# First attention of a two-layer block: 256-column products as three float32r passes, one key/value ring, POOL multiplies by the inverse sums

**Profiler page.** How to read it: one execution, slowest core, us unless ns; L and a number is a source line. 1 busy time by engine, 2 the same in 40 slices (tenths; PEclk the granted TensorE clock), 3 DMA queues, 4 the chain that set the end, 5 groups by cost and what they waited for, 6 DMA issues and landing times.

```text
span 473.7 us, 8069 instructions
## 1 busy us (share of the span) xinstructions
PE 452.1 (95%) x2934; PEld 386.8 (82%) x2934; DVE 287.5 (61%) x851; ACT 212.6 (45%) x554; POOL 59.9 (13%) x94
## 2 busy tenths in 40 slices
PE   2999999899999999999999989999998999999997
PEld 2788888698998989898989779999986755658897
DVE  5646564667676766667666555667789953545111
ACT  3454730356566566566555777233253052232000
POOL 3050000000000000000000000011345269600000
PEclk9999999999999999999999999999999999999999
DMA  6900510101000010100000000000499369910011
GB/s 202 237 28 1 178 64 26 45 1 41 5 20 27 1 46 1 46 1 0 2 1 1 1 1 1 1 1 0 172 301 292 94 166 291 309 29 2 0 46 44
DMA packets 40439, 32.32 MB, mean 68 GB/s; under 512 B 6432, under 2 KB 38864, under 8 KB 40400
## 3 DMA queue, kind: packets, MB, share of 16 engines
q1 hardware_dynamic: 40400, 31.80, 24.0%
HBM read 30.75 MB, written 1.05 MB: 67 GB/s over the span
## 4 chain that ended last, share of the span: by engine, by line
PE 87%; ACT 5%; DVE 4%; issue 3%; DMA 1%; POOL 0%; ACTq 0%; DVEq 0%
PE bank L796 16%; PE bank L797 15%; PE bank L798 15%; PE bank L964 5%; PE bank L946 5%; PE bank L1178 4%; PE bank L953 4%; PE bank L1109 3%; PE bank L965 3%; PE bank L945 2%; PE bank L1150 2%; PE bank L1217 2%; PE bank L1216 2%; PE bank L1214 1%; PE bank L1170 1%
## 5 line engine op out<-in xcount | busy, mean ns | idle before, releaser
L628 ACT ACTIVATE arena<-arena,nmax 128x128 f32<-128x128 f32 x64 | 25.7, 402 | 77.7 <-DVE nmax L1381 77.4
L796 PE MATMUL bank<-XTl,WA 128*128 128x512 f32 x128 | 53.9, 421 | 3.0 <-POOL WA L487 1.8
L798 PE MATMUL bank<-XTh,WA 128*128 128x512 f32 x128 | 51.2, 400 | 0.0
L797 PE MATMUL bank<-XTh,WA 128*128 128x512 f32 x128 | 51.1, 399 | 0.0
L504 POOL TENSOR_TENSOR arena<-arena 128x256 f32<-128x256 f32 x20 | 16.6, 855 | 266.1 <-ACT arena L691 247.2
L1370 DVE COPY arena<-bank 128x512 f32<-128x512 f32 x32 | 22.1, 691 | 30.7 <-PE bank L798 30.7
L964 PE MATMUL bank<-arena 128*128 128x256 f32 x128 | 39.6, 391 | 1.1 <-ACT arena L637 1.1
L1367 DVE TENSOR_SCALAR arena<-bank,VC 128x512 f32<-128x512 f32 x32 | 23.8, 748 | 24.9 <-PE bank L798 24.9
L796 PE MATMUL bank<-WA,XTh 128*128 128x256 f32 x128 | 38.3, 299 | 0.0
L946 PE MATMUL bank<-arena 128*128 128x256 f32 x128 | 38.2, 381 | 0.0
L797 PE MATMUL bank<-WA,XTl 128*128 128x256 f32 x128 | 35.8, 280 | 0.0
(11 more groups left out here) (288 smaller groups left out, 1189.6 us busy)
## 6 DMA issues: line engine op xcount, KB each, us to landing
arena<-in_L_ffn_Wg SPq DMA_DIRECT2D x6, 704.0 KB, 8.5
arena<-in_L_ffn_Wu SPq DMA_DIRECT2D x6, 704.0 KB, 10.1
arena<-in_L_ffn_Wd SPq DMA_DIRECT2D x6, 512.0 KB, 8.3
arena<-in_L_attn_Wq SPq DMA_DIRECT2D x4, 512.0 KB, 6.9
arena<-in_L_attn_Wk SPq DMA_DIRECT2D x8, 256.0 KB, 2.6
arena<-in_L_attn_Wv SPq DMA_DIRECT2D x8, 256.0 KB, 3.2
arena<-in_L_attn_Wo SPq DMA_DIRECT2D x1, 2048.0 KB, 9.4
arena<-in_L_ffn_Wd SPq DMA_DIRECT2D x6, 192.0 KB, 7.7
```

Of the source, the lines that this page charges most:

```text
L628: nc.scalar.activation(Pb[i][:, 0:128], Pb[i][:, 0:128], ACT.Exp, bias=nmax[:, i, 0:1], scale=-1.0, accum_out=psumr[:, i, 0:1])
L796: pe.matmul(dst, wh, xl, start=start, stop=False)
L797: pe.matmul(dst, wl, xh, start=False, stop=False)
L798: return pe.matmul(dst, wh, xh, start=False, stop=stop)
```

**Starting point.**

| what | value |
|---|---|
| time, median of 3 runs (lowest to highest) | 476.18 us (475.53 to 476.19) |
| profiled execution: its own time, its span | 475.46 us, 473.7 us |
| granted TensorE clock | 1.000 |
| busy share of the span: PE, PEld, DVE, ACT, POOL | 95%, 82%, 61%, 45%, 13% |
| chain that ended last: PE, ACT, DVE | 87%, 5%, 4% |
| L1379, L1381 DVE maxima of 128 and 256 columns, mean | 286, 420 ns |
| L1389, L1390 DVE multiplications of 128 and 256 columns, mean | 288, 348 ns |
| L1367, L1370 DVE copies of a key or a value block, mean | 748, 691 ns |

**Task.**

```python
x = L0_attn_x                               # (4, 256, 256), float32
xn = _layernorm(x)
x = x + _L0_attn_ref(xn, ...) + _L0_ffn_ref(xn, ...)   # layer 0
xn = _layernorm(x)
x = x + _L1_attn_ref(xn, ...) + _L1_ffn_ref(xn, ...)   # layer 1
return x

def _L0_attn_ref(x, Wq, bq, Wk, bk, Wv, bv, Wo, bo):
    b, t, _ = x.shape                       # 4, 256
    h, dh = (16, 128)
    scale = 1.0 / np.sqrt(dh)
    q = (x @ Wq + bq).reshape(b, h, t, dh)
    k = (x @ Wk + bk).reshape(b, t, h, dh).transpose(0, 2, 3, 1)
    v = (x @ Wv + bv).reshape(b, t, h, dh).transpose(0, 2, 1, 3)
    logits = jnp.einsum('bhtd,bhds->bhts', q, k) * scale
    mask = jnp.triu(jnp.full((t, t), -jnp.inf), k=1)
    weights = jax.nn.softmax(logits + mask, axis=-1)
    out = jnp.einsum('bhts,bhsd->bhtd', weights, v)
    out = out.transpose(0, 2, 1, 3).reshape(b, t, h * dh)
    return out @ Wo + bo
```

**Modification.**

- The 256-column products of scores and heads become three float32r passes over high and low parts; the 128-column ones stay float32, with operands in tiles of their own (`KP`, `VP`, `PTP`). DVE makes the low part of the transposed probabilities (`t_low`), POOL both parts of the queries (`query_parts`), ACT the high and DVE the low part of keys, DVE both of values.
- Keys and values have one ring instead of two; blocks are projected 6 units ahead instead of 11, in another order (`FILL`), and each unit waits for its own block.
- POOL multiplies by the inverse sums, in one instruction of 384 columns.
- The parts of the output weights are made in other units, their low parts one unit after the high ones. Key/value weights are split in two halves in two units. The output weights are loaded later, and the first output products are moved to units 58 to 63.
- The first scores are issued after 5 blocks instead of 11. The scaled expert rows (`WXA`) and one tile of split heads (`OSX`) lie elsewhere.

```diff
-WO_AT = [16, 19, 22, 26, 53, 55, 57, 59]
-O_AT = {56: 0, 58: 2, 62: 1}
+WO_AT = [22, 23, 30, 31, 58, 59, 61, 62]
+O_AT = {58: 0, 60: 2, 62: 1}
+FILL = (0, 1, 2, 4, 5, 6, 3, 7)
+KC = {f: i + 1 for i, f in enumerate(FILL)}
-AHEAD = 11
+AHEAD = 6
...
# POOL
+            def query_parts(u):
+                _, _, b, h = unit(u)
+                q = QO[:, h, b, 128:256]
+                if u >= 3:
+                    pool.wait_ge(s_S, u - 2)
+                pool.tensor_copy(QH[:, u % 3], q).then_inc(s_q1, 1)
+                pool.wait_ge(s_q1, u + 1)
+                pool.tensor_tensor(QL[:, u % 3], q, QH[:, u % 3].bitcast(F32), ALU.subtract).then_inc(s_qh, 1)
+
+            def normalise(u):
+                i = u % 3
+                pool.wait_ge(s_ri, u + 1)
+                pr = Pb[i].rearrange("p (k n) -> p k n", k=3)
+                r = rinv[:, i].rearrange("p a k -> p (a k)")[:, 1:4]
+                pool.tensor_tensor(pr, pr, r[:, :, None].to_broadcast([P, 3, P]), ALU.mult).then_inc(s_p, 1)
+
+            for u in range(4):
+                query_parts(u)
+            normalise(0)
+            query_parts(4)
+            normalise(1)
+            for u in range(UNITS):
+                if u + 5 < UNITS:
+                    query_parts(u + 5)
+                if u + 2 < UNITS:
+                    normalise(u + 2)
...
# ACT
+            def key_high(n):
+                p, f = n // 8, FILL[n % 8]
+                if f >= 4:
+                    return
+                hh, half = f // 2, f % 2
+                act.wait_ge(s_kf, n + 1)
+                if p >= 1:
+                    act.wait_ge(s_S, 8 * (p - 1) + 4 * hh + 2 * half + 2)
+                nc.scalar.activation(KH[:, hh, 512 * half:512 * half + 512], pb[6 + n % 2][:], ACT.Identity,
+                                     bias=VC[:, 16 + 2 * p + hh:17 + 2 * p + hh]).then_inc(s_kh, 1)
...
             def t_copy(u):
-                nc.scalar.activation(PTb[:, u % 2], pb[2 + u % 2][:, 0:384], ACT.Copy).then_inc(s_Tc, 1)
+                nc.scalar.activation(PTH[:, u % 2], pb[2 + u % 2][:, 0:256], ACT.Copy)
+                nc.scalar.activation(PTP[:, u % 2], pb[2 + u % 2][:, 256:384], ACT.Copy).then_inc(s_Tc, 1)
...
             for u in range(UNITS):
-                if u >= 1:
-                    o_copy(u - 1)
+                if u + 1 < UNITS:
+                    t_copy(u + 1)
                 if u + 3 < UNITS:
                     exps(u + 3)
-                if u + 1 < UNITS:
-                    t_copy(u + 1)
+                o_copy(u)
+                if u + AHEAD < UNITS:
+                    key_high(u + AHEAD)
...
-                if u % 8 == 5 and u // 8 + 3 < PAIRS:
-                    act.wait_ge(s_kv, 32 * (u // 8 + 4))
-                    w_high(4 + u // 8 + 3, KVR.rearrange("p a c n -> p (a c n)"))
-            o_copy(UNITS - 1)
+                if u % 8 in (2, 3) and u // 8 + 2 < PAIRS:
+                    w_high_part(4 + u // 8 + 2, u % 8 - 2)
...
# TensorE
             def scores(u):
                 p, hh, b, h = unit(u)
-                if u % 8 == 0:
-                    pe.wait_ge(s_kc, 8 * p + 4)
+                pe.wait_ge(s_kc, 8 * p + KC[2 * hh + b // 2])
+                pe.wait_ge(s_qh, u + 1)
                 if u >= 2:
                     pe.wait_ge(s_m, u - 1)
-                s, k = pb[u % 2], KT[:, p % 2, hh]
-                pe.matmul(s[:, 0:128], QO[:, h, b, 0:128], k[:, T * b:T * b + 128], start=True, stop=True)
-                pe.matmul(s[:, 128:384], QO[:, h, b, 128:256], k[:, T * b:T * b + 256], start=True, stop=True).then_inc(s_S, 1)
+                s, i = pb[u % 2], u % 3
+                pe.matmul(s[:, 0:128], QO[:, h, b, 0:128], KP[:, hh, b], start=True, stop=True)
+                mm3(s[:, 128:384], QH[:, i], QL[:, i], KH[:, hh, T * b:T * b + T], KL[:, hh, T * b:T * b + T],
+                    True, True).then_inc(s_S, 1)
...
             def heads(u):
-                pe.wait_ge(s_Tc, u + 1)
-                if u % 8 == 0:
-                    pe.wait_ge(s_kc, 8 * p + 8)
+                pe.wait_ge(s_Tl, u + 1)
+                if hh == 0:
+                    pe.wait_ge(s_kc, 8 * p + KC[4 + b])
...
-                o = pb[4 + u % 2][:, 0:256]
-                pe.matmul(o, V[:, p % 2, 2 * b, P * hh:P * hh + P], PTb[:, u % 2, 0:256], start=True, stop=False)
-                pe.matmul(o[:, 128:256], V[:, p % 2, 2 * b + 1, P * hh:P * hh + P], PTb[:, u % 2, 256:384],
-                          start=False, stop=True).then_inc(s_O, 1)
+                o, i, ds = pb[4 + u % 2][:, 0:256], u % 2, slice(P * hh, P * hh + P)
+                mm3(o, VH[:, b, ds], VL[:, b, ds], PTH[:, i], PTL[:, i], True, False)
+                pe.matmul(o[:, 128:256], VP[:, b, ds], PTP[:, i], start=False, stop=True).then_inc(s_O, 1)
...
-            FIRST_OUT = {54: lambda: out_small(0, 0), 55: lambda: out_small(0, 1),
...
+            FIRST_OUT = {58: lambda: (out_small(0, 0), out_small(0, 1)), 59: lambda: (out_small(1, 0), out_small(1, 1)),
+                         60: lambda: out_heads(0, 0), 61: lambda: out_heads(0, 1),
+                         62: lambda: out_heads(2, 0), 63: lambda: out_heads(2, 1)}
...
-                if n == 3:
+                if n == 4:
                     experts_turn(0)
-                if n == 5:
-                    experts_turn(1)
-            pe.wait_ge(s_wxa, NT)
-            pe.wait_ge(s_wxc, 4)
-            scores(0)
-            scores(1)
+                    scores(0)
+                    scores(1)
+            experts_turn(1)
             scores(2)
             turn(0)
+            pe.wait_ge(s_wxc, 4)
...
# DVE
             def fill_copy(n):
...
                 if f < 4:
...
+                    dve.wait_ge(s_kh, 4 * p + (0, 1, 2, 3)[f] + 1)
+                    nc.vector.tensor_scalar(KP[:, hh, 2 * half:2 * half + 2], bank[:].rearrange("p (b s n) -> p b s n", b=2, s=2)[:, :, 0],
+                                            bias, None, ALU.add)
+                    nc.vector.scalar_tensor_tensor(out=KL[:, hh, ts], in0=bank[:], scalar=bias, in1=KH[:, hh, ts].bitcast(F32),
+                                                   op0=ALU.add, op1=ALU.subtract).then_inc(s_kc, 1)
                 else:
...
+                    nc.vector.tensor_copy(VH[:, b], bank[:, 0:256]).then_inc(s_vh, 1)
+                    nc.vector.tensor_copy(VP[:, b], bank[:, 256:512])
+                    dve.wait_ge(s_vh, 4 * p + b + 1)
+                    nc.vector.tensor_tensor(VL[:, b], bank[:, 0:256], VH[:, b].bitcast(F32), ALU.subtract).then_inc(s_kc, 1)
...
-            def normalise(u):
+            def inverse_sums(u):
...
-                nc.vector.reciprocal(rinv[:, i], psumr[:, i]).then_inc(s_ri, 1)
-                dve.wait_ge(s_ri, u + 1)
-                nc.vector.tensor_scalar(Pb[i][:, 0:128], Pb[i][:, 0:128], rinv[:, i, 0:1], None, ALU.mult)
-                nc.vector.tensor_scalar(Pb[i][:, 128:384], Pb[i][:, 128:384], rinv[:, i, 1:2], None, ALU.mult).then_inc(s_p, 1)
+                nc.vector.reciprocal(rinv[:, i], psumr[:, i, :, None].to_broadcast([P, 2, 2])).then_inc(s_ri, 1)
+
+            def t_low(u):
+                dve.wait_ge(s_Tc, u + 1)
+                nc.vector.tensor_tensor(PTL[:, u % 2], pb[2 + u % 2][:, 0:256], PTH[:, u % 2].bitcast(F32), ALU.subtract).then_inc(s_Tl, 1)
...
             for u in range(UNITS):
+                if u + 2 < UNITS:
+                    inverse_sums(u + 2)
                 if u + 3 < UNITS:
                     max_of(u + 3)
-                if u + 2 < UNITS:
-                    normalise(u + 2)
...
+                if u + 1 < UNITS:
+                    t_low(u + 1)
+                if u + AHEAD - 1 < UNITS:
+                    fill_copy(u + AHEAD - 1)
...
+                if u % 8 in (4, 5) and u // 8 + 2 < PAIRS:
+                    w_low_part(4 + u // 8 + 2, u % 8 - 4)
```

More of the change, by code:

```diff
@@ L102, in program @@
         KTf = region(20480, 4096)
-        KT = KTf.rearrange("p (a h n) -> p a h n", a=2, h=2)
+        KP = region(20480, 1024).rearrange("p (h b n) -> p h b n", h=2, b=B)
+        KH, KL = (nc.alloc_sbuf_tensor_at(f"K{i}", [P, 2, N], FR, offset=at0 + 4 * (21504 + 2048 * i)) for i in range(2))
         XN = KTf[:, 0:2048].rearrange("p (j d) -> p j d", j=NT)
-        WXA = KTf[:, 2048:4096].rearrange("p (j d) -> p j d", j=NT)
+        WXA = [region(16384 + D * j, D) for j in range(NT)]
         Vf = region(24576, 4096)
-        V = Vf.rearrange("p (a j n) -> p a j n", a=2, j=NT)
+        VH, VL = (nc.alloc_sbuf_tensor_at(f"V{i}", [P, B, 2 * DH], FR, offset=at0 + 4 * (25600 + 1024 * i)) for i in range(2))
+        VP = region(27648, 1024).rearrange("p (b n) -> p b n", b=B)
         stW = Vf[:, 0:512].rearrange("p (o i) -> p o i", o=2)
@@ L118, in program @@
         Pb = [region(28672, 384), region(29056, 384), region(32768, 384)]
-        PTb = region(29440, 768).rearrange("p (i n) -> p i n", i=2)
```

(148 more changed lines are left out.)

3 lines of the change are left out of this document (removed).

**Outcome.** New time over old: 0.9633, so faster.

| | before | after |
|---|---|---|
| time, median (lowest to highest) | 476.19 us (475.53 to 476.34) | 458.47 us (458.18 to 458.78) |
| profiled execution: its own time, its span | 475.46, 473.7 us | 458.18, 456.4 us |
| busy share: PE, PEld, DVE, ACT, POOL | 95, 82, 61, 45, 13% | 96, 85, 66, 52, 35% |

The ratio is 0.9633, with a 95% interval of 0.9618 to 0.9647: the kernel became 17.7 us faster, where 9.2 us were forecast and 464 us was the lower end of the range.

What follows compares the result with a forecast made beforehand. The prediction took TensorE's matmul pipe as the bound: 476.2 us, less 11.5 for shorter passes, plus 3.0 for stalls and a slower start, less 1.0 in the last units, gave 466.7 us; it predicted 467.0 us, between 464.0 and 473.0.

Steps and rivals of the forecast that it cites:

- the first mechanism: 256-column products of scores and heads: three float32r passes hold TensorE's pipe some 0.34 us, against 0.44 us for one float32 product.
- The pipe is never idle there: TensorE, 200 to 250 us: busy all 50.00 us, so the whole 11.5 us saved over 64 units is on the path.
- the last units 1 us: Last units: TensorE has filler up to unit 63, which gives back about 1 us.
- its sum of 466.7 us: Whole kernel: 476.2 - 11.5 + 3.0 - 1.0 = 466.7 us.
- the 1.5 us for stalls: Loop: 1.5 us taken off the gain for stalls where weight splits fall and for float32/float32r changes.
- 11.5 us forecast: Scores and heads: about 0.18 us saved per unit, 11.5 us over 64 units.
- a gain of 0.09 us for each converted product: Scores and heads: each of a unit's two converted products gives back about 0.09 us.
- The estimate of 2.5 us of DVE per unit: DVE: about 2.5 us of work in a unit of 2.86 us, which fits with little room where weight splits fall.
- POOL's 1.7 to 2 us: POOL: multiplying 384 columns and splitting the queries takes some 1.7 to 2 us per unit, which fits.
- the way to slower that the prediction named: DVE comes to 3.1 us or more and sets the unit; time about 480 us; chance of any slower result 0.11.
- A start slower by 1.5 us: Start: 1.5 us lost, as the first softmax chain has only one block of projection and one turn beside it.

**Why the prediction was wrong about the size.**

The kernel went from 476.2 to 458.5 us. The direction and the first mechanism were right; the forecast of 467.0 us held about half of the gain, and most of what it missed is one term: the waits of TensorE that the new order removed.

- **The main cause, in two halves.** Three float32r passes in place of one float32 product, twice in a unit, gave some 9.8 us: with single float32 products in the changed kernel it took 468.3 us. The other 8 us came with the new order of the instructions, above all from waits that the old order had caused. ACT makes the high part of a piece of output weights or heads, DVE the low part. DVE's order had the low part in the same unit, so it stood still until ACT's high part was there, six times for 1.3 to 1.7 us in the last units, 8.9 us in all, with the next maxima, inverse sums and multiplication queued behind. TensorE's transposes then came late. Moving the low parts one unit later in the kernel before, and nothing else, took it from 476.4 to 470.3 us.

- **"The pipe is never idle there" was the step that failed.** The prediction took the shorter passes for the only gain within the units, since TensorE never waited there. This was read in one stretch, 200 to 250 us, and used for all 64 units. In that stretch it very nearly holds. Between the heads of unit 52 and those of unit 63, behind the last projection block, TensorE was busy 28.48 of 31.03 us, and overlapping records hide part of the waits. With the low parts one unit later the same matmuls took 26.59 us. The prediction gave the last units 1 us, for another reason (work for TensorE up to unit 63); the diff's shift of the low parts by one unit was not priced at all. Against its sum of 466.7 us, the passes gave 1.7 us less, the 1.5 us for stalls were not lost, and the start was 2.8 us better; the remaining 5.6 us of the miss are waits within the units, beyond the 1 us that was priced.

- **The passes: 11.5 us forecast, 9.8 us measured.** The sum took three distances of 0.11 us inside a run of float32r products, and a gain of 0.09 us for each converted product, where its own 0.44 and 0.34 leave 0.10. Between float32 neighbours the three passes hold the pipe for 0.36 us: the first one from 199.96 to 200.16, the others 0.12 us each, less some 0.08 us by which the first overlaps the product ahead of it. The float32 product held it for 0.435 us. So one converted product gives 0.077 us, not 0.09, and 128 of them 9.8 us. The Trainium skill, "FP8 and Floating Point Precision", section "TensorE Precision Notes", says that true FP32 takes four passes through the array. The trace agrees: 0.435 us against 0.117 us for one float32r product of 256 columns is a factor of 3.7.

- **1.5 us for stalls and changes of type.** The changes of type are in the 0.36 us. Stalls there were none: from 88.6 us on to the end of the loop the trace lists no wait of TensorE. The estimate of 2.5 us of DVE per unit was 2.30 us in fact (18.37 us in 8 units), and POOL's 1.7 to 2 us were 1.5 us (12.2 us in 8 units, one multiplication 0.83 us). DVE did not set the unit, which was the way to slower that the prediction named. The margin was real, though: with the multiplication back on DVE it was 96% busy in ordinary units, and the kernel took 461.1 us.

- **A start slower by 1.5 us.** It was 1.3 us faster. The heads of the first unit begin at 88.01 us instead of 96.37 us, and their end comes 8.3 us sooner; five blocks of 12 passes of 0.117 us, 7.0 us, have only moved into the loop. Before, TensorE came 0.9 us late to the first transposes of the expert rows, for DVE (its starts are 77.53 and 78.69 us); after, it does not wait there. In both kernels it waits for the first softmax chain. Before, the last scores and the first transposes lie 2.00 us apart (93.00 to 95.00 us), for all the 11 blocks stored ahead: these were already done and could fill nothing. After, a block and a turn of the expert rows run between the second and the third scores, and the first transposes come 0.24 us behind the pass ahead of them (85.09 to 85.33). The wait has moved to the second transposes, 0.88 us behind their last pass (86.22 to 87.10), and to the first heads, some 0.5 us late. Summed up, the chain cost TensorE 1.9 us before and 1.4 us after.

- **POOL's part gave nothing by itself.** In the kernel before, POOL multiplying took 477.0 us against 476.4. It pays only with the shorter unit: there its removal costs 2.6 us, all of it in the units 24 to 39, where the low parts of the output weights come on top of DVE's other work.

- **One more wait of the old order.** Before, 8 units with a split of key/value weights took 24.53 us and 8 without it 24.32 us, five times, about 1 us in all; after, groups with and without it take 23.1 us. One of the five lies within 200 to 250 us, and the busy time of 50.00 us does not show it, as the records of TensorE overlap. The rows give the cause: DVE's low part of the key/value weights stands ahead of the maxima, and the exponentials, ACT's copy and the heads come later by it.

```profile
114.52 1.23 DVE L1254 TENSOR_TENSOR WA<-arena,WA 128x1024 fp32r<-128x1024 f32 x1
...
115.66 0.28 DVE L1379 CUSTOM_DVE_ANT_0 arena<-bank,posm 128x128 f32<-128x128 f32 x1
...
116.34 0.40 ACT L628 ACTIVATE arena<-arena,nmax 128x128 f32<-128x128 f32 x1 [1.56 <-DVE nmax L1381]
```

- **What stays open.** The parts do not add up one by one. In the changed kernel the shift of the low parts is worth 3.1 us (461.6 us without it), in the kernel before 6.1 us. So in the changed kernel the other changes of order cover half of what the shift gives. By place, the traces of the kernel before and of the changed kernel with single float32 products account for the 8 us: the start gave 1.4 us, the units with a split of key/value weights 1.1 us, units 16 to 23 0.8 us, and the stretch from the heads of unit 52 to those of unit 63 5.1 us, when the work moved into or out of it is taken off; what follows took 0.3 us more. The shift alone, in the kernel before, gave 0.8 us and 4.4 us of these. What work for TensorE in each of the last units, ACT's order, the start and the split of key/value weights in halves give singly is not shown: none of these was run alone.

**What to carry to other kernels.**

Read an engine's list as a queue: in these kernels a low part for which DVE stood 1.71 us held up the maxima, inverse sums and multiplication behind it, though they were on the critical path and it was not. Put an instruction that waits for another engine where its operand has long been there; a shift by one unit cost four lines and gave 6.1 us of 476. Read the waits of the steady stretch and of the first and last units apart: a pipe that is full for 50 us in the middle says nothing of the last ten units, where there is less filler. And price a conversion from the distance between its real neighbours, the change of type included.

**What the runs showed of the hardware.**

With POOL's multiplication in the kernel before, the last scores ahead of the first transposes and these transposes lay 2.33 us apart instead of 2.00 us (TensorE idle 1.73 us instead of 1.40), and the granted clock of TensorE fell to half for some 3 us behind this gap. Windows of the kernel before with POOL multiplying (PE, PEld, DVE, ACT, POOL busy, granted clock):

```profile
94.00:95.00 1.00, 0.00 (x0) 0.00 (x0) 0.54 (x4) 1.00 (x6) 0.56 (x1) 1.00 0.00 0
95.00:96.00 1.00, 0.67 (x5) 0.68 (x6) 0.00 (x0) 0.48 (x3) 1.00 (x2) 0.87 0.00 0
96.00:97.00 1.00, 1.00 (x5) 0.71 (x5) 0.00 (x0) 0.40 (x1) 0.06 (x1) 0.50 0.00 0
97.00:98.00 1.00, 1.00 (x5) 0.93 (x4) 0.73 (x5) 0.13 (x1) 0.00 (x0) 0.50 0.09 16
98.00:99.00 1.00, 1.00 (x5) 0.90 (x4) 0.00 (x0) 1.00 (x5) 0.83 (x1) 0.50 0.00 0
```

and of the kernel before, where it stays at its higher level:

```profile
94.00:95.00 1.00, 0.00 (x1) 0.00 (x1) 0.96 (x6) 1.00 (x6) 0.00 (x0) 1.00 0.00 0
95.00:96.00 1.00, 1.00 (x7) 0.94 (x8) 0.56 (x3) 0.81 (x3) 0.00 (x0) 1.00 0.00 0
```

0.50 is the 1.2 GHz level of the two. Parts of float32 products that lie 0.22 us apart at full clock then lay 0.43 us apart. Not every execution of that kernel showed it: seven kept a mean clock of 1.000 and took 476.5 to 477.3 us, three had 0.996 and took 477.7 to 478.2, in the mean 1.0 us more. With the low parts later as well, two executions of four had 0.996. That the longer gap is the reason is not shown, as most executions had the gap and not the fall. The Trainium skill, "TensorE: Matmul & The Clock Gate", section "Part 1: The HAM clock gate (the "warmup" mystery)", says that the clock is passed at half rate by default and that activity releases it; the fall came behind 1.73 us without a matmul, and agrees.

One POOL multiplication of 384 columns took 0.83 us, where the two DVE instructions for the same columns take 0.29 and 0.35 us, a factor of 1.3 by the sums; but the DVE form has a column of scalars in place of the second tile. The same form on both engines, the subtraction of two tiles in SBUF of 512 columns, took 1.27 us on POOL and 0.69 us on DVE in the kernel before, a factor of 1.8. The Trainium skill, "GPSIMD Engine Reference", section "4.1 Engine selection", puts two-input operations on GPSIMD at about half the speed of VectorE; the second pair agrees.
